# First token half of a rank product taken from x^T and the differences, with scaled weights, and a new order of steps on every engine

## What was changed

The first token half of the first row no longer waits for `y0`. The rank product is linear, so it is taken as `xnT` with `wx0_s`, plus `delta` with `wx0_mu`, which is `wx0_s` scaled by `mu0`; ScalarE makes this in two instructions. That doubles the products of this half (8 in place of 4, twice) and removes the `mix0_half` of this half from VectorE. Six products of zeros between the first steps are gone. The halvings of |w2| become three separate steps on GpSimd, still in a row. The lists of all engines and of the loads are in a new order.

```diff
+            def scale_wx0(n, p):                      # ScalarE
+                landed(act, "mu")
+                landed(act, "rank")
+                for a in range(HB):
+                    last = act.activation(wx0_mu[:, a, :], wx0_s[:, a, :], ACT.Identity, scale=mu0_s[:, a:a + 1])
+                last.then_inc(wx0_ready, 1)

+            do(load_group, ROW0, "mix")
+            do(load_group, ROW0, "mu")
             do(load_group, ROW0, "b1")
-            do(load_group, ROW0, "mu")
             do(load_group, ROW0, "mix_w")
-            do(load_group, ROW0, "mix")
             do(x_out, ROW0, 0)
+            do(scale_wx0, ROW0)
+            do(x_high, ROW0, 0)
             do(x_out, ROW0, 1)
-            do(x_high, ROW0, 0)
             do(xpw_tanh, ROW0)
             do(xp_tanh, ROW0)

             do(shift, ROW0, 0)                        # VectorE
-            do(mix0_half, ROW0, 0)
             do(shift, ROW0, 1)
             do(mix0_half, ROW0, 1)
...
+            def rank_x(n, p):                         # TensorE
+                landed_once(pe, "rank", n)
+                pe.wait_ge(zeros_ready, 1)
+                pe.wait_ge(xnT_ready, 1)
+                mm(front_ps[:, T:T + HT], [(wx0_s[:, a, 2 * R:], xnT[:, p, a, 1:HT + 1]) for a in range(HB)], stop=False)
+                pe.wait_ge(wx0_ready, 1)
+                pe.wait_ge(delta_ready, 1)
+                mm(front_ps[:, T:T + HT], [(wx0_mu[:, a, 2 * R:], delta[:, p, a, 0:HT]) for a in range(HB)], start=False)\
+                    .then_inc(xp_psum, 1)
+
+            def rank_xw(n, p):
+                ... the same with columns 0:2 * R into front_ps[0:Q, 0:HT]

             def rank_w(n, p):
...
-                    for j in range(2):
+                    for j in range(0 if p else 1, 2):

             do(x_transpose, ROW0, 1)
-            do(warm_up, ROW0, 1)                      # five times
-            do(rank_half, ROW0, 0)
+            do(rank_x, ROW0)
+            do(rank_xw, ROW0)
+            do(rank_w, ROW0)
             do(rank_half, ROW0, 1)
-            do(rank_w, ROW0)
-            do(warm_up, ROW0, 1)
             do(mus_w, ROW0)
...
             do(mus, ROW0, 2)
+            do(mus, ROW0, 3)
             do(w_rank, ROW0)
-            do(mus, ROW0, 3)
...
             do(ffn1, ROW0, 0)
+            do(mus_w, ROW1)
             do(alpha_out, ROW0)
-            do(mus_w, ROW1)
+            do(ffn1, ROW0, 1)
             do(diagonal, ROW0)
-            do(ffn1, ROW0, 1)
             do(v_proj, ROW0, 0)
             do(mus, ROW1, 0)
             do(level, ROW0, 0)
             do(ffn2, ROW0, 0)
-            do(ffn1, ROW0, 2)
             do(v_proj, ROW0, 1)
             do(level, ROW0, 1)
+            do(ffn1, ROW0, 2)
...
+            do(attend_states, ROW0)
             do(mus, ROW1, 2)
-            do(ffn2, ROW0, 5)
+            do(attend, ROW0)
             do(ffn1, ROW0, 7)
-            do(attend_states, ROW0)
-            do(attend, ROW0)
...
             do(g_proj, ROW1, 0)
-            do(o_proj, ROW0, 0)
             do(ffn2, ROW1, 6)
             do(ffn2, ROW1, 7)
             do(g_proj, ROW1, 1)
+            do(o_proj, ROW0, 0)
```

More of the change, by code:

```diff
@@ L66, in rwkv6_gated_ffn @@
         wx0_s = sb("wx0_s", [P, HB, 2 * R + P], F32)
+        wx0_mu = sb("wx0_mu", [P, HB, 2 * R + P], F32)
         wx2_s = sb("wx2_s", [P, 2, HID], F32)
@@ L193, in rwkv6_gated_ffn @@
         y0_ready = sem("y0_ready")
+        wx0_ready = sem("wx0_ready")
         xpw_psum = sem("xpw_psum")
@@ L386, in _ @@
             do(load_group, ROW0, "rank")
+            do(load_group, ROW0, "w")
+            do(load_x, ROW1, 0)
             do(load_x, ROW1, 1)
-            do(load_x, ROW1, 0)
             do(load_group, ROW0, "rk")
-            do(load_group, ROW0, "w")
             do(load_group, ROW0, "w1_cols")
@@ L394, in _ @@
             do(load_group, ROW0, "v")
+            do(load_group, ROW0, "g")
             do(load_group, ROW0, "heads")
-            do(load_group, ROW0, "g")
             do(load_group, ROW0, "end")
@@ L557, in _ @@
             do(ln_apply, ROW1, 0)
+            do(ln_apply, ROW1, 1)
             do(x_high, ROW0, 1)
-            do(ln_apply, ROW1, 1)
+            do(x_out, ROW1, 0)
             do(x_high, ROW1, 0)
-            do(x_out, ROW1, 0)
+            do(x_out, ROW1, 1)
             do(x_high, ROW1, 1)
-            do(x_out, ROW1, 1)
             do(sign_in, ROW0)
@@ L568, in _ @@
             do(decay, ROW0)
-            do(swap_in, ROW0)
             do(r_out, ROW0)
@@ L573, in _ @@
             do(gelu, ROW0, 0)
+            do(gelu, ROW0, 1)
+            do(swap_in, ROW0)
             do(sign_out, ROW0)
-            do(gelu, ROW0, 1)
             do(v_out, ROW0, 0)
+            do(v_out, ROW0, 1)
             do(gelu, ROW0, 2)
-            do(v_out, ROW0, 1)
             do(gelu, ROW0, 3)
             do(g_tanh, ROW0, 0)
+            do(w_tanh, ROW1)
             do(gelu, ROW0, 4)
-            do(w_tanh, ROW1)
+            do(kt_out, ROW0)
             do(gelu, ROW0, 5)
             do(decay, ROW1)
-            do(kt_out, ROW0)
+            do(g_tanh, ROW0, 1)
             do(gelu, ROW0, 6)
-            do(g_tanh, ROW0, 1)
+            do(o_square, ROW0, 1)
+            do(o_square, ROW0, 0)
+            do(k_out, ROW1)
             do(gelu, ROW0, 7)
-            do(o_square, ROW0, 0)
-            do(o_square, ROW0, 1)
-            do(k_out, ROW1)
             do(r_out, ROW1)
@@ L597, in _ @@
             do(v_out, ROW1, 0)
+            do(o_affine, ROW0, 0)
             do(gelu, ROW1, 4)
-            do(z_tanh, ROW0)
             do(gelu, ROW1, 5)
@@ L603, in _ @@
             do(gelu, ROW1, 6)
-            do(o_affine, ROW0, 0)
+            do(z_tanh, ROW0)
             do(gelu, ROW1, 7)
+            do(o_square, ROW1, 1)
+            do(o_square, ROW1, 0)
             do(o_affine, ROW0, 1)
-            do(o_square, ROW1, 0)
-            do(o_square, ROW1, 1)
             do(g_tanh, ROW1, 0)
@@ L660, in h_low, with w2_halve @@
                     .then_inc(hl_ready, 1)
+            def w2_halve(n, p, k):
+                pool.wait_ge(w2_abs_done, 1)
+                if k:
+                    pool.wait_ge(w2_halved[k - 1], 1)
+                m = MT >> (k + 1)
+                pool.tensor_tensor(w2_abs[:, 0:m, :], w2_abs[:, 0:m, :], w2_abs[:, m:2 * m, :], ALU.add)\
+                    .then_inc(w2_halved[k], 1)
             def mix_sum(n, p, k):
@@ L688, in residual @@
                     .then_inc(out_ready[b], 1)
[L691 to L698, removed]
             do(ln_power, ROW0, 0)
@@ L706, in _ @@
             do(mix_sum, ROW0, MR)
-            do(w2_halve, ROW0)
+            do(w2_halve, ROW0, 0)
+            do(w2_halve, ROW0, 1)
+            do(w2_halve, ROW0, 2)
             do(mix_sum, ROW0, MV)
+            do(decay_level, ROW0, 1)
             do(h_low, ROW0, 0)
-            do(decay_level, ROW0, 1)
             do(decay_level, ROW0, 2)
             do(diagonal_in, ROW0)
-            do(decay_level, ROW0, 3)
             do(k_step, ROW0, 0)
             do(h_low, ROW0, 1)
+            do(decay_level, ROW0, 3)
             do(mix_sum, ROW0, MG)
+            do(k_step, ROW0, 1)
+            do(mix_sum, ROW1, MW)
+            do(k_step, ROW0, 2)
+            do(h_low, ROW0, 2)
+            do(k_step, ROW0, 3)
             do(decay_level, ROW0, 4)
+            do(h_low, ROW0, 3)
             do(decay_level, ROW0, 5)
-            do(k_step, ROW0, 1)
+            do(k_step, ROW0, 4)
+            do(k_step, ROW0, 5)
             do(decay_level, ROW0, 6)
[L721 to L726, removed]
             do(h_low, ROW0, 4)
             do(h_low, ROW0, 5)
-            do(k_step, ROW0, 5)
             do(mix_sum, ROW1, MK)
-            do(decay_level, ROW1, 1)
-            do(decay_level, ROW1, 2)
-            do(decay_level, ROW1, 3)
             do(mix_sum, ROW1, MR)
             do(h_low, ROW0, 6)
+            do(decay_level, ROW1, 1)
+            do(o_power, ROW0, 1)
+            do(o_power, ROW0, 0)
             do(h_low, ROW0, 7)
-            do(o_power, ROW0, 0)
-            do(o_power, ROW0, 1)
             do(mix_sum, ROW1, MV)
@@ L742, in _ @@
             do(k_step, ROW1, 0)
-            do(decay_level, ROW1, 4)
-            do(decay_level, ROW1, 5)
             do(h_low, ROW1, 1)
@@ L747, in _ @@
             do(h_low, ROW1, 2)
+            do(decay_level, ROW1, 2)
             do(k_step, ROW1, 2)
+            do(decay_level, ROW1, 3)
+            do(decay_level, ROW1, 4)
             do(h_low, ROW1, 3)
+            do(decay_level, ROW1, 5)
+            do(decay_level, ROW1, 6)
             do(k_step, ROW1, 3)
-            do(decay_level, ROW1, 6)
             do(h_low, ROW1, 4)
@@ L755, in _ @@
             do(h_low, ROW1, 5)
+            do(h_low, ROW1, 6)
             do(mix_sum, ROW1, MG)
-            do(h_low, ROW1, 6)
             do(h_low, ROW1, 7)
+            do(o_power, ROW1, 1)
             do(o_power, ROW1, 0)
```

(85 more changed lines are left out.)

## The computation

```python
def _L0_attn_ref(x, ...):                    # x is the layer norm of the input
    shifted = jnp.pad(x, ((0, 0), (1, 0), (0, 0)))[:, :-1]
    delta = shifted - x
    xp = jnp.tanh((x + delta * mu0) @ W_x0.T)            # the rank product, 5*32 outputs
    mus = jnp.einsum('blnr,hnr->blnh', xp.reshape(..., 5, R), W_x2.reshape(HID, 5, R)) + x_bias
    mu_r, mu_w, mu_k, mu_v, mu_g = (mus[:, :, i] for i in range(5))
    r = (x + delta * mu_r) @ W_r.T
    w = -exp(jnp.tanh((x + delta * mu_w) @ W_w1.T) @ W_w2.T + b_w2)
    k, v, g = ((x + delta * mu) @ W.T for mu, W in ...)
    o = _rwkv6_scan(r, k, v, w, bonus)       # S = exp(w) S + k v;  o = r (S + u k v)
    o = groupnorm(o) * gn_weight + gn_bias
    return (o * silu(g)) @ W_o.T

def _L0_ffn_ref(x, w1, b1, w2, b2):          # binary weights: alpha * sign(w), alpha = mean |w|
    h = gelu(x @ (alpha1 * sign(w1)).T + b1)
    return h @ (alpha2 * sign(w2)).T + b2

xn = _layernorm(x)
out = x + _L0_attn_ref(xn) * silu(_L0_ffn_ref(xn))
```

## Where the time went without the edit

| | |
|---|---|
| median of 3 runs | 120.08 us (119.83 to 120.54) |
| profiled execution | 120.23 us; span of its slowest core, core 1, 118.4 us |
| spans of the 8 cores | 115.2 to 118.4 us |
| TensorE busy in the span | 110.7 us, 94% |
| VectorE, ScalarE, GpSimd busy | 81.1, 61.9, 81.0 us |
| chain that ended last | TensorE 77%, VectorE 12%, issue 4%, DMA 3% |
| TensorE's idle time before the product of \|w2\| (alpha) | 0.76 us, at 32.34 us |

### One profiled run, no edit

The page is one execution under the profiler, slowest core; times in us unless marked ns, Lnnn a source line. Parts: engine busy times, 40 slices in busy tenths (PEclk is TensorE's granted clock), DMA queues, the critical chain, the costliest instruction groups (busy, mean ns, idle before and its releaser), DMA issues.

```text
span 118.4 us, 2994 instructions; the slowest of 8 cores (115.2 to 118.4 us)
## 1 busy us (share of the span) xinstructions
PE 110.7 (94%) x1210; PEld 70.0 (59%) x1210; DVE 81.1 (69%) x145; ACT 61.9 (52%) x93; POOL 81.0 (68%) x74
## 2 busy tenths in 40 slices
PE   5999999899799999999999999999979999999970
PEld 4758553333366576665465735867647676686840
DVE  0478949999464186759437978594675539599972
ACT  0054097749797242641988544444671687703700
POOL 3050226936989399995999998799859495592380
PEclk9999999999985999999999999999999999999999
DMA  0887999930000000000000000000000000002025
GB/s 25 232 212 175 398 324 332 256 119 0 0 0 0 0 0 6 3 0 6 3 0 6 6 0 0 0 6 0 0 6 0 0 6 6 0 0 89 3 88 178
DMA packets 6717, 7.34 MB, mean 62 GB/s; under 512 B 2160, under 2 KB 6192, under 8 KB 6320
## 3 DMA queue, kind: packets, MB, share of 16 engines
q1 hardware_dynamic: 5984, 6.95, 18.8%
q10 hardware_dynamic: 720, 0.21, 1.0%
HBM read 6.11 MB, written 1.05 MB: 60 GB/s over the span
## 4 chain that ended last, share of the span: by engine, by line
PE 77%; DVE 12%; issue 4%; DMA 3%; ACT 1%; DVEq 0%
PE back_ps L1137 19%; PE proj_ps L1137 19%; PE front_ps L1137 12%; PE hid_ps L1137 12%; PE ffn_ps L1137 10%; DMA xt<-in_x 3%; DVE sgt L985 1%; DVE Rp L935 1%; DVE stats L774 1%; DVE y L848 1%; DVE ffn_ps L878 1%; DVE gate L892 1%; DVE zh L886 1%; PE ffn_ps L1152 1%; DVE on L966 1%
## 5 line engine op out<-in xcount | busy, mean ns | idle before, releaser
L343 POOL TENSOR_TENSOR y<-y,xnT 128x1024 f32<-128x1024 f32 x10 | 22.6, 2266 | 3.8 <-DVE y L848 2.5
L432 ACT ACTIVATE hh<-hid_ps,b_s,alpha 128x512 f16<-128x512 f32 x16 | 12.4, 777 | 20.6 <-PE hid_ps L1137 16.6
L659 POOL TENSOR_TENSOR hl<-hf,hh 128x512 f16<-128x512 f32 x16 | 20.8, 1303 | 2.1 <-ACT hf L432 2.1
L935 DVE TENSOR_TENSOR Rp<-Rp,D 128x512 f32<-128x512 f32 x12 | 10.7, 892 | 10.4 <-PE back_ps L1137 10.4
L1137 PE MATMUL proj_ps<-y,wp_s 128*128 128x512 f32 x32 | 15.6, 609 | 0.1
L652 POOL TENSOR_TENSOR Kc<-Kc,D 128x256 f32<-128x256 f32 x12 | 10.8, 896 | 6.7 <-PE back_ps L1137 6.4
L1137 PE MATMUL ffn_ps<-sign,hh 128*128 128x256 f16 x64 | 14.9, 274 | 0.0
L1137 PE MATMUL ffn_ps<-sign,hl 128*128 128x256 f16 x64 | 14.8, 273 | 0.0
L922 DVE COPY_PREDICATED PT<-masks_s,back_ps 128x512 f32<-128x512 uint8 x12 | 10.9, 909 | 3.8 <-PE back_ps L1137 3.8
L1137 PE MATMUL hid_ps<-xh,sign 128*128 128x512 f16 x32 | 12.6, 395 | 0.0
L1137 PE MATMUL hid_ps<-xl,sign 128*128 128x512 f16 x32 | 12.6, 395 | 0.0
(11 more groups left out here) (132 smaller groups left out, 210.5 us busy)
## 6 DMA issues: line engine op xcount, KB each, us to landing
xt<-in_x SPq DMA_DIRECT2D x4, 256.0 KB, 5.9
PT<-in_w_cols SPq DMA_DIRECT2D x1, 1024.0 KB, 7.0
gate<-in_w_cols SPq DMA_DIRECT2D x1, 1024.0 KB, 10.1
vf<-in_w_rows SPq DMA_DIRECT2D x1, 1024.0 KB, 12.7
out_y<-xt SPq DMA_DIRECT2D x3, 256.0 KB, 2.2
wp_s<-in_wv SPq DMA_DIRECT2D x1, 256.0 KB, 13.1
wp_s<-in_wg SPq DMA_DIRECT2D x1, 256.0 KB, 11.6
wo_s<-in_wo SPq DMA_DIRECT2D x1, 256.0 KB, 6.3
```

Of the source, the lines that this page charges most:

```text
L343: eng.tensor_tensor(y[:, p, k, :, :], y[:, p, k, :, :], xnT[:, p, :, 1:T + 1], ALU.add)\
L432: last = act.activation(dst[:, m % 2, :], hid_ps[:, :], ACT.Gelu, bias=b1_s[:, m:m + 1], scale=alpha1[:, m:m + 1])
L659: pool.tensor_tensor(hl[:, m % 2, :], hf[:, m % 2, :], hh[:, m % 2, :], ALU.subtract)\
L935: dve.tensor_tensor(late, late, decay_of(p, l, 0).unsqueeze(1).to_broadcast([P, 2, T // (2 * m), m]), ALU.mult).then_inc(r_upd, 1)
```

## On the chip

Change in run time: +1.4%.

The changed kernel took 122.56 us (median; 121.28 to 126.35), the kernel before 120.25 us beside it. The ratio of the two is 1.0143, with a 95% interval of 1.0083 to 1.0204: slower by about 1.7 us, where 118.3 us was forecast.

What follows compares the result with a forecast made beforehand. TensorE, busy 94% of the span, was taken to bound the kernel. 0.5 us of front and about 1.3 us of the clock's 1.6 gave 118.3 us, with a range of 117.1 to 120.3.

Steps and rivals of the forecast that it cites:

- The front: Start of the kernel up to the first expansion: tanh some 0.8 us and expansion 0.5 us earlier, 0.5 us usable.
- The wait for the gelu: Second hidden chunk, now ahead of the diagonal: about 1 us idle, eating what moving the alpha product saves.
- The clock: Slowest core's half clock around 36 us: expected to go in most executions, about 1.3 of 1.6 us gained.
- the rival that I had named: New idle time or missing zero products pull some core's clock down longer or twice: 121.2 us; slower by over 0.5%: 0.15.
- The tail: End of the kernel, bound by VectorE, whose work there is only reordered: no gain.

Runs made afterwards that it cites:

- another pair of GpSimd's steps: On the changed kernel with TensorE's order put back, GpSimd's first decay product put back behind its first `h_low`; ratio 1.0088 to the kernel before.
- The front alone: The kernel before with only scaled weights, the two products from x^T and the differences, and six products of zeros gone; later lists unchanged; 119.97 us, ratio 0.9949.

## Afterwards

### Why the prediction was wrong

**The main cause.** The changed kernel is 1.4% slower because of two places in the new order. With TensorE's order between the first hidden chunk and the v product put back alone, the ratio to before fell from 1.0143 to 1.0055. With one pair of GpSimd's steps swapped as well (the small fifth decay product ahead of the low half of the fourth hidden chunk, below the GpSimd swap), it fell to 0.9977. In the first place TensorE waits for the first gelu and the v product starts 0.48 us later than before. In the second, behind the fourth level of the recurrence, it waits 0.86 us for a step of VectorE that GpSimd delays. From a core's first transpose to its last addition, cores at full clock took 107.2 us in the changed kernel and 105.7 with TensorE's order put back, which on these cores took the second wait away too. Cores that dipped, that is, fell to half clock for a stretch, took 108.9, 108.1 with that order, and 107.1 with the GpSimd swap as well. The ratios do not tell which place costs more by itself: TensorE's order put back together with another pair of GpSimd's steps, which moved nothing on TensorE, measured 1.0088.

The waits of core 3 add up. The v product is 0.48 us late and the levels wait 0.85. The second row's levels wait 0.41 us in place of 0.65, and the tail is 0.13 shorter. That is 0.96 us, and the last addition came 0.99 us later (107.20 in place of 106.21 us after the first transpose).

**The front: right.** I gave the new rank product of the first half 0.5 us. The front alone, on the kernel before, measured a ratio of 0.9949 (0.9902 to 0.9996), and the second row's rank product came 0.56 us earlier on core 3. The median spans of cores without a dip did not show this gain (116.4 against 116.3 us). In the changed kernel with all its new lists the rank product came 0.35 us earlier. The loss is on top of this gain.

**The wait for the gelu: seen, and sized wrongly.** I said that the second hidden chunk, now ahead of the diagonal products, would idle about 1 us for the gelu, and that this only eats what moving the alpha product saves. The wait measured 1.21 us, and 0.30 us more came behind the small diagonal products, where the v product waited for VectorE's centring of its weights. The v product starts 0.48 us later than before, counted from the first transpose, in place of 0.5 us earlier. With TensorE's order put back it starts 0.7 us earlier than in the changed kernel. The old order had laid the diagonal products into this very wait: a step that needs no gelu had stood where it was free.

**The clock: the step that turned the forecast over.** I expected the half clock of the slowest core to go in most executions, since dense products were put between the thin ones, and gave it 1.3 of the 1.8 us. It became more frequent. Counting cores with a mean granted clock under 0.99, 69 of 264 dipped in the kernel before and 8 of 16 in the kernel after; with the GpSimd swap alone, which keeps the waits, 21 of 40. With TensorE's order put back it was 12 of 40, with that other pair of GpSimd's put back beside it 29 of 72, and with the GpSimd swap beside it 17 of 64. Products of zeros in the two waits, and nothing else changed, gave 0 of 80. Windows of core 5 in the kernel after show what TensorE did before its clock fell (stretch, its length, busy time of TensorE, its weight load, VectorE, ScalarE and GpSimd, granted clock):

```profile
33.00:34.00 1.00, 0.00 (x0) 0.00 (x0) 0.97 (x3) 0.98 (x2) 1.00 (x2) 1.00 0.00 0
34.00:35.00 1.00, 0.96 (x6) 0.59 (x6) 0.96 (x2) 0.00 (x0) 1.00 (x2) 1.00 0.00 0
35.00:36.00 1.00, 0.86 (x9) 0.77 (x7) 1.00 (x1) 0.89 (x2) 1.00 (x2) 1.00 0.00 0
36.00:37.00 1.00, 0.85 (x2) 0.76 (x3) 1.00 (x3) 1.00 (x4) 0.36 (x1) 0.57 0.00 0
37.00:38.00 1.00, 1.00 (x3) 0.76 (x3) 0.67 (x3) 1.00 (x1) 0.33 (x1) 0.50 0.00 0
```

A whole microsecond without a product, thin products after it, a second short wait, and then half clock, 1.00 to 0.50, that is 2.4 to 1.2 GHz. The Trainium skill, "TensorE: Matmul & The Clock Gate", section "What's actually happening", names a busy state at 2.4 GHz and an idle state at 1.2 GHz; the trace agrees with the two levels, 1.00 and 0.50 in the windows here. The dense products of the second hidden chunk, 0.9 us of them between the wait and the thin products, did not keep the clock up on this core; I had read their being there as if the wait weren't.

Of the rival that I had named, one half came true and one did not. The new idle time does pull the clock down. The missing products of zeros do not: with the front alone, which drops them too, 12 of 56 cores dipped. And the rival put the whole loss on the clock, where most of it is on the path of every core.

**What a dip is worth.** I took the next slowest core of one profile as the time without it. The size was right: dipped cores take 1.6 us more than others before (117.9 against 116.3 us) and 1.8 us more after. But the metric is the slowest of eight cores, and of 33 executions of the kernel before only two had no dipped core (118.76 and 119.23 us). For the forecast gain the dip had to go from nearly all cores at once. As 31 of 33 executions had a dipped core already, its becoming twice as frequent is not what makes up most of the loss: the spans of dipped and undipped cores both grew, by 1.45 and 1.25 us.

**The levels: not in the forecast at all.** I left the middle of the kernel out of the sum. Behind the fourth level, on all eight cores, GpSimd's low half of a hidden chunk starts 30 to 40 ns ahead of VectorE's product into `Rp`; this then takes 1.67 us, and the next level waits about 0.86 us. With the small fifth decay product of GpSimd put ahead, VectorE takes about 0.68 us and TensorE's wait is gone on all eight. The kernel before has the same collision in the second row's levels, at 84 us: on four of eight cores VectorE's product takes 1.67 to 1.69 us and TensorE waits 0.65 or 0.66 us. This is why its cores at full clock take either 105.5 or 106.2 us from the first transpose to the last addition. The new lists avoid that one, and wait 0.41 us in two pieces in the second row instead.

**The tail: right.** No gain was forecast there. From the start of the second row's last attention products to the last addition it took 15.63 us before (98.16 to 113.79, core 3) and 15.50 after (99.11 to 114.61): 0.13 us, and VectorE's work there was only reordered.

**What stays open.** Long dips (a mean clock under 0.975) became more frequent. Over all executions they were on 5 of 384 cores before and 5 of 32 after, on 12 of 48 with the GpSimd swap alone, and on 12 of 160 in the two runs with TensorE's order put back; why a dip is long is not shown. The GpSimd swap alone showed its wait gone on all eight cores, but not a gain in the ratio that can be told from none; that its long dips hid the gain is my reading and not shown.

### What to carry to other kernels

When a step is moved ahead of another on a full engine, ask what it waits for and which step used to fill that wait; small products that need nothing belong into it. With the time set by the slowest of eight cores, count over all cores and several executions how often something happens before giving it a price. In steps of VectorE and GpSimd that start within tens of nanoseconds of each other, look who is first: a small step put between can be worth most of a microsecond.

### What the runs showed of the hardware that was not expected

A product of VectorE with both operands in SBUF and one of GpSimd's hardly overlap here: the second waits the first out. The same pair measured, with GpSimd 30 ns ahead, 1.67 us for VectorE and 1.15 for GpSimd; with VectorE 140 ns ahead, 0.73 and 1.61. The Trainium skill, "SBUF — State Buffer", section "SBUF: two separate sides", says that the two engines' shared port pair is held for a whole instruction by whoever starts first; the traces agree but for 0.13 us, since 1.15 and 0.68 less the 30 ns are 1.80 and 1.67 was measured. Leads of 30 and 140 ns went with the winner. In the second row of the kernel before, GpSimd's start is recorded 10 to 30 ns ahead on every core, and at 10 or 20 ns either engine won. Timelines of core 3 (30 ns) and of core 4 (10 ns):

```profile
83.86 1.16 POOL L659 TENSOR_TENSOR hl<-hf,hh 128x512 f16<-128x512 f32 x1
83.89 1.67 DVE L935 TENSOR_TENSOR Rp<-Rp,D 128x512 f32<-128x512 f32 x1
```

```profile
83.89 1.71 POOL L659 TENSOR_TENSOR hl<-hf,hh 128x512 f16<-128x512 f32 x1
83.90 0.68 DVE L935 TENSOR_TENSOR Rp<-Rp,D 128x512 f32<-128x512 f32 x1
```

It makes two states of one kernel. With TensorE's order put back, six cores had the short step and the two that dipped earlier the long one, so that a dip of the clock went with 0.86 us more of waiting 15 us later.

Twelve f32 instructions of zeros (six products) in the two waits kept every core's mean clock at 0.994 or above, where without them half of the cores fell to 0.50. They cost the path 0.7 us from the first transpose to the last addition (107.9 against 107.2 us), since ten of them took 2.32 us in a wait of 1.21.
